# A graph layer's term rows: from one fp32 matmul to two fp32r matmuls of split operands

## The chip, the cores and the metric

The kernel runs on one core of a Trainium2 chip. The core has five engines with instruction streams of their own: TensorE (PE in the profile; its weight loads are PEld), VectorE (DVE), ScalarE (ACT), GpSimd (POOL) and SyncE (SP). They meet only at semaphores. The metric is the device time of one execution in microseconds; of several executions the median counts.

## The reference

One message-passing layer over a graph of 12500 nodes and 412500 edges sorted by destination:

```python
h = jnp.maximum(_layernorm(x, axis=-1), 0.0)
e_feat = jnp.concatenate([h[src], h[dst], edge_attr], axis=-1)
v = jax.nn.relu(e_feat @ W1 + b1) @ W2 + b2
x_cand = jax.ops.segment_max(v, dst, num_segments=num_nodes)
return x + jnp.maximum(x_cand, h[:, -32:])
```

x, h, edge_attr and the output have 32 columns, W1 is 96 by 64 and W2 is 64 by 32, all in float32.

## The kernel before

**Setup.** x is loaded into x_even and normalised to h, which goes to HBM as a table of rows for the gathers (L288, L293). For every node the part of the first layer that belongs to a destination, h times the middle third of W1, is made once and stored in HBM as term rows (node_terms L305, stores L406). dst is turned into per-chunk masks and positions (keep_rows, loc_rows); the loop of L899 to L927 writes differences of neighbouring dst into falls, which is a view of edge_hot, and reads them twice. The space of x_even is then reused for index tables, and x itself is loaded into it again, on SP's queue, ahead of the loop (L411, two DMAs of win_dmas: L299 and L303).

**Loop.** The edges run in 403 chunks of 1024, two chunks to a pair, 202 pairs. Every engine has a step(i, v) of its own for pair v. A chunk needs h[src] as 8 columns of 128 rows. 13 of the 16 columns of a pair are fetched by GpSimd, each with one indirect DMA that takes 128 row numbers from idx in SBUF and writes rows of h to feat (L517, up to 8 pairs ahead in a ring of 16 chunks; follow, L491, ties it to VectorE's progress 7 pairs behind). The other 3 are selected on chip: VectorE builds a one-hot (place_keys, L983), TensorE multiplies it with a table of h in two fp32r parts (select, L608, 14 matmuls of 448 columns), VectorE picks and reduces (take_selected, L994 and L1001, through sel_tmp).

For pair v, TensorE turns the features (L575), ScalarE copies them below the edge attributes in feat_t (L777), and first_layer adds two products for each chunk in PSUM: w1_blk with feat_t (L617) and the chunk's term rows with edge_hot (L619), both fp32. A chunk's edges fall into a window of 64 nodes, so its 128 term rows are one slot of term_ring, loaded by SP (load_terms, L336), and edge_hot is a one-hot of 128 by 512 that VectorE makes from the loaded locations (place_edges, L976). ScalarE rectifies (L758), TensorE applies W2 (second_layer, L628), ScalarE adds the bias (L786), VectorE takes a running maximum (scan, L965), TensorE turns it (L638), ScalarE and VectorE split it into two fp32r parts (L770 and L1018), TensorE picks the segment ends with a one-hot (L649), and VectorE folds them into best (keep_best, L1033).

**Order.** Each step is written out by hand. TensorE: turn the ends of pair v-2, turn the features of v, one select, pick the ends of v-2, second layer of v-1, first layer of v, two selects. ScalarE: rectify v-1, take_ends v-2, take_features v, add_bias v-1. VectorE: scan and place_ends of v-2, place_edges of v, take a selected column, split_ends v-2, take another, keep_best v-2, take a third. SP's queue loads keys, terms, masks and indices by groups of four chunks (group, L428); ScalarE's queue loads locations and attributes (load_rows). place_edges waits for the loads of its group (s_aux) and for the last matmul of the first layer of v-1 (hid_sum).

**End.** TensorE turns best, VectorE reduces it over four blocks (L1110) and takes the maximum with h (L1114), GpSimd adds x from x_even (L547, L549), SP stores (L299, L303).

## Time and profile before

| what | value |
|---|---|
| median of 3 runs | 3399.03 us (3394.15 to 3399.92) |
| the profiled execution, by itself | 3395.84 us |
| its span in the trace | 3394.0 us |
| mean granted TensorE clock | 0.976 |
| instructions | 50502 |
| HBM read and written | 250.01 and 11.62 MB |

The span runs from the first to the last instruction of the trace; 1.84 us of the execution's own time lie outside it. A group of instructions is named by the line of the kernel, the engine, the operation and its tiles, output first (term_ring, loc_ring and keep_ring are views of dst_rows and appear by that name; cent, h_even and the term rows' staging are views of best, the staging of the masks is feat_t). "Issue" is idle time in which an engine waited for nothing that the profile shows. The fp32 matmuls have two records for each matmul of the program, the fp32r ones have one. TensorE's matmuls are pipelined, so in the lists the durations of neighbours overlap; in the chain of waits they do not.

### The profile page before, as it was taken

What the parts mean: (1) busy time and instruction counts of PE and PEld (TensorE: products, weight loads), DVE (VectorE), ACT (ScalarE), POOL (GpSimd) and SP (SyncE); (2) the same over time, 40 slices, a digit from 0 to 9 for tenths busy, and PEclk for the clock granted to TensorE, in tenths of its full rate; (3) what the DMA queues carried; (4) which work ended last, traced back from release to release, by engine and by line L of the source; (5) the groups of instructions that cost most, each with busy time, mean ns of one, the idle gap of its engine ahead of it and who ended that gap; (6) DMA issues with size and microseconds to landing.
All of it is one profiled execution on the core that took longest, in us unless ns stands there. A gap on an engine that the chain in (4) does not pass through costs nothing.

```text
span 3394.0 us, 50502 instructions
## 1 busy us (share of the span) xinstructions
PE 3143.3 (93%) x14306; PEld 2377.7 (70%) x14306; DVE 2536.5 (75%) x4366; ACT 748.6 (22%) x1058; POOL 2533.3 (75%) x2651
## 2 busy tenths in 40 slices
PE   2699999999999999999999999999999999999996
PEld 1477777777777777676777777777776777777774
DVE  8387887887887777777777777776777777777776
ACT  5022222222222222222222222222222222222221
POOL 6777777777777777777777777777777777777774
PEclk9799999999999999999999999999999999999998
DMA  5623333333333333333333333333333333333331
GB/s 129 158 70 81 81 80 77 79 79 81 80 77 81 75 78 70 76 73 74 72 74 77 71 76 71 76 76 70 76 73 74 74 74 75 69 78 72 75 70 33
DMA packets 239673, 263.56 MB, mean 78 GB/s; under 512 B 80044, under 2 KB 193310, under 8 KB 233072
## 3 DMA queue, kind: packets, MB, share of 16 engines
q10 hardware_dynamic: 20790, 103.55, 12.3%
q1 hardware_dynamic: 134330, 115.08, 11.2%
q0 software_dynamic: 84352, 43.18, 10.5%
q14 instruction: 189, 1.55, 0.2%
q8 instruction: 12, 0.20, 0.0%
HBM read 250.01 MB, written 11.62 MB: 77 GB/s over the span
## 4 chain that ended last, share of the span: by engine, by line
POOL 46%; PE 29%; issue 15%; DVE 4%; DMA 3%; SPq 2%; POOLq 1%; DVEq 0%; ACT 0%
POOL feat L517 46%; PE ps_spare L608 16%; PE ps_hid L617 3%; PE ps_hid L619 3%; DMA feat<-h_rows,idx 2%; PE ps_picked L649 2%; PE ps_val L628 2%; PE ps_feat L575 1%; SPq L336 1%; PE ps_val L638 1%; DVE feat_t L919 1%; DVE sel_tmp L994 0%; POOLq L505 0%; SPq L303 0%; DVE best L1033 0%
## 5 line engine op out<-in xcount | busy, mean ns | idle before, releaser
L517 POOL DMA_INDIRECT feat<-h_rows,idx x2620 | 2516.5, 960 | 817.4 <-issue 790.2
L608 PE MATMUL ps_spare<-table,key_hot 128*128 128x448 f32 x8456 | 1942.7, 385 | 31.0 <-DVE key_hot L983 25.0
L608 PEld LDWEIGHTS ps_spare<-table,key_hot 128*128 128x128 f32 x8456 | 1616.0, 193 | 266.1 <-issue 127.6
L1033 DVE TENSOR_TENSOR best<-ps_picked,best 32x64 f32 x1612 | 356.1, 221 | 565.9 <-PE ps_picked L649 376.9
L983 DVE TENSOR_TENSOR key_hot<-key_ring,ps_iota 128x896 fp32r<-128x896 f32 x604 | 650.7, 1078 | 30.4 <-DMA key_ring<-key_rows 30.4
L617 PE MATMUL ps_hid<-feat_t,w_blk 128*128 128x512 f32 x806 | 432.7, 618 | 0.0
L994 DVE SCALAR_TENSOR_TENSOR sel_tmp<-off_place,offset,ps_spare 128x448 f32<-128x448 f32 x604 | 407.4, 675 | 12.3 <-PE ps_spare L608 9.3
L619 PE MATMUL ps_hid<-edge_hot,dst_rows 128*128 128x512 f32 x806 | 411.6, 592 | 0.0
L1001 DVE TENSOR_REDUCE feat<-sel_tmp 128x32 f32<-128x448 f32 x604 | 374.5, 620 | 20.8
L758 ACT ACTIVATE hidden<-ps_hid,b_col 128x1024 f32<-128x1024 f32 x202 | 225.4, 1116 | 606.3 <-PE ps_hid L619 606.3
L770 ACT CAST ends<-ps_val 128x512 fp32r<-128x512 f32 x202 | 118.2, 585 | 1020.7 <-PE ps_val L638 1015.7
L617 PEld LDWEIGHTS ps_hid<-feat_t,w_blk 128*128 128x128 f32 x806 | 136.8, 189 | 259.4 <-issue 259.3
L786 ACT ACTIVATE ps_val<-ps_val,b_col 128x512 f32<-128x512 f32 x202 | 133.5, 661 | 765.2 <-PE ps_val L628 765.2
L619 PEld LDWEIGHTS ps_hid<-edge_hot,dst_rows 128*128 128x128 f32 x806 | 153.1, 190 | 192.8 <-issue 192.8
L777 ACT COPY feat_t<-ps_feat 64x512 f32<-64x512 f32 x404 | 234.4, 580 | 176.1 <-PE ps_feat L575 173.7
L965 DVE TENSOR_TENSOR_SCAN running<-dst_rows,ps_val 128x512 f32<-128x512 bf16 x202 | 244.7, 1212 | 34.2 <-issue 34.2
L1018 DVE TENSOR_TENSOR ends<-ps_val,ends 128x512 fp32r<-128x512 f32 x202 | 139.3, 689 | 154.1 <-ACT ends L770 154.1
L575 PE MATMUL ps_feat<-ident,feat 128*128 128x128 f32 x806 | 138.7, 282 | 120.1 <-DMA feat<-h_rows,idx 120.1
L1009 DVE TENSOR_TENSOR end_hot<-ps_iota,end_all 128x1024 fp32r<-128x1024 f32 x202 | 241.7, 1196 | 0.0
L649 PE MATMUL ps_picked<-end_hot,ends 128*128 128x256 f32 x1612 | 225.0, 282 | 2.3 <-DVE ends L1018 2.3
L649 PEld LDWEIGHTS ps_picked<-end_hot,ends 128*128 128x128 f32 x1612 | 220.5, 190 | 8.3 <-DVE ends L1018 3.0
L628 PE MATMUL ps_val<-hidden,w_blk 128*64 128x512 f32 (+1 forms) x808 | 217.5, 617 | 0.0
(122 smaller groups left out, 770.8 us busy)
## 6 DMA issues: line engine op xcount, KB each, us to landing
dst_rows<-loc_rows ACTq DMA_DIRECT2D x98, 512.0 KB
feat_t<-attr_rows_in ACTq DMA_DIRECT2D x98, 512.0 KB
feat<-h_rows,idx POOLq DMA_INDIRECT x2620
key_ring<-key_rows SPq DMA_DIRECT2D x101, 384.0 KB, 3.4
dst_rows<-term_rows SPq DMA_DIRECT2D x404, 64.0 KB
dst_rows<-keep_rows SPq DMA_DIRECT2D x100, 256.0 KB
term_rows<-best SPq DMA_DIRECT2D x3, 1792.0 KB
idx<-src_cols_in SPq DMA_DIRECT2D x51, 32.0 KB
```

Source lines behind the costliest of these rows:

```text
L517: nc.gpsimd.indirect_dma_start(feat[:, slot, k, :], None, h_dram, bass.IndirectOffsetOnAxis(ap=idx[:, c % IDX, k:k + 1].bitcast(U32), axis=0),
L608: mm = pe.matmul(ps_sel[j % 2], key_hot[:, j % HOTS, g, :], table[half][:, g, :], start=(g == 0 and half == 0), stop=(g == SG - 1 and half ...
L617: pe.matmul(ps_hid[:, c, :], w1_blk[:], feat_t[:, slot, :], start=True, stop=False, skip_group_check=True)
L619: mm = pe.matmul(ps_hid[:, c, :], term_ring[:, slot, :], edge_hot[:, c, :], start=False, stop=True, skip_group_check=True)
L628: mm = pe.matmul(ps_val[HID * r:HID * r + HID, 0:n * 2 * P], w2_blk[:], hidden[:, 0:n, r, :], start=True, stop=True, skip_group_check=True)
L649: mm = pe.matmul(ps_picked[:, Q * WIN * c:Q * WIN * c + Q * WIN], ends[half][:, c, b, :], end_hot[:, c, Q * b:Q * b + Q, :].rearrange("p q ...
L965: nc.vector.tensor_tensor_scan(running[:, 0:n, :, :].rearrange("p c b n -> p (c b n)"), keep_ring[:, slot:slot + n, :].rearrange("p c n -> ...
L983: nc.vector.tensor_tensor(key_hot[:, j % HOTS, :, :], key_ring[:, j % (4 * SEL), :].unsqueeze(1).broadcast_to([P, SG, P]), key_place.unsqu ...
L994: nc.vector.scalar_tensor_tensor(out=sel_tmp[:].rearrange("p (f a) -> p f a", a=SA), in0=off_place[:].unsqueeze(1).broadcast_to([P, D, SA] ...
L1001: nc.vector.tensor_reduce(feat[:, c % UNROLL, k, :], sel_tmp[:].rearrange("p (f a) -> p f a", a=SA), AX.X, ALU.add).then_inc(S["sel_ready" ...
L1009: nc.vector.tensor_tensor(end_hot[:, 0:n, :, :].rearrange("p c k n -> p (c k) n"), iota_view[:, 0:n * COLS, :], (end_all[:, c:c + n, :] if ...
L1033: mm = nc.vector.tensor_tensor(col, ps_picked[D * q:D * q + D, to:to + WIN], col, ALU.max)
```

## The change

The one-hot edge_hot becomes fp32r. For each pair ScalarE copies the two slots of term rows into term_half[0], which rounds them to fp32r (round_terms, between rectify and take_ends), and VectorE subtracts that copy from the rows into term_half[1] (split_terms, straight after place_edges). TensorE multiplies both halves with edge_hot into the same PSUM sum, and first_layer waits for the split besides. round_terms waits for the loads of its group; split_terms waits for round_terms. To make room, sel_tmp and falls move into a part of x_even that was unused, falls in bf16, and so x is loaded again only behind the loop: after the last group SP waits for the last selected column and then issues the two DMAs. Ahead of the loop SP no longer waits for off_step, and it waits for key_out a few lines later.

```diff
--- before.py
+++ after.py
@@ -103,12 +103,12 @@
         key_hot = sb("key_hot", [P, HOTS, SG, P], F32R)
         key_ring = sb("key_ring", [P, 4 * SEL, P])
         offset = sb("offset", [P, NSEL])
-        sel_tmp = sb("sel_tmp", [P, SN])
         key_i = sb("key_i", [P, SG], I32)
         off_i = sb("off_i", [P, SA], I32)
         off_place = sb("off_place", [P, SA])
 
-        edge_hot = sb("edge_hot", [P, 2, 4 * P])
+        edge_hot = sb("edge_hot", [P, 2, 4 * P], F32R)
+        term_half = [sb(f"term_half{n}", [P, 2, P], F32R) for n in range(2)]
         end_hot = sb("end_hot", [P, 2, COLS, WIN], F32R)
         feat_t = sb("feat_t", [P, RING, 4 * P])
         hidden = sb("hidden", [P, 2, 2, 2 * P])
@@ -147,7 +147,6 @@
         term_rows = best[:, 0:2 * T * HID].rearrange("p (t k) -> p t k", k=2 * HID)
         term_stage = term_rows[:, :, HID:2 * HID]
         turned_h = [running[:, par, :, :] for par in range(2)]
-        falls = edge_hot[:].rearrange("p c e -> p (c e)")
         staged = [feat_t[:, 2 * n:2 * n + 2, :].rearrange("p a c -> p (a c)") for n in range(4)]
         loc_stage = staged[1].bitcast(BF16).rearrange("p (m e) -> p m e", m=2)
         keep_stage = staged[2].bitcast(BF16).rearrange("p (m q n) -> p m q n", m=2, q=Q)
@@ -165,6 +164,9 @@
         key_src = spare[:, NSB * P:2 * NSB * P].bitcast(I32).rearrange("p (b e) -> p b e", e=P)
         off_src = spare[:, 2 * NSB * P:2 * NSB * P + NSEL].bitcast(I32)
         off_key = spare[:, 2 * NSB * P + NSEL:2 * NSB * P + 2 * NSEL]
+        unused = 2 * NSB * P + 2 * NSEL
+        falls = spare[:, unused:unused + CE // 2].bitcast(BF16)
+        sel_tmp = spare[:, unused:unused + SN]
         any_dst = loc_ring[0:1, 0:2, :].rearrange("p r e -> p (r e)").bitcast(I32)
 
         ps_feat = pb("ps_feat")
@@ -188,7 +190,7 @@
         s_names = """const_ready root_ready blocks_ready w_in row_pad pads dst_in firsts_in x_win_in
             cent_done sq_done var_ready std_ready norm_step h_even_done h_stored
             base_step fall_done keep_staged end_staged half_ready end_turned end_kept loc_staged stage_pad zeros_ready term_stored
-            chunk_begun followed feat_turned feat_t_ready edge_hot_ready hid_sum hid_ready val_sum val_ready
+            chunk_begun followed term_hi_ready term_split feat_turned feat_t_ready edge_hot_ready hid_sum hid_ready val_sum val_ready
             best_half run_ready ends_turned ends_ready ends_split pick_ready best_done best_zero
             check_step worst_ready flag_turned flag_ready
             fin_turned fin_max fin_step out_ready out_done
@@ -406,9 +408,6 @@
                 sp.dma_start(term_dram[a * P:z * P, :].rearrange("(t p) k -> p t k", p=P),
                              term_rows[:, a:z, :]).then_inc(S["term_stored"], 16)
             sp.wait_ge(S["h_stored"], EVEN)
-            sp.wait_ge(S["key_out"], 16 * NSB)
-            sp.wait_ge(S["off_step"], 5)
-            win_dmas(sp.dma_start, x, x_even, False, 0, T, S["x_win_in"])
 
             sp.wait_ge(S["firsts_in"], 16)
             for n in range(2):
@@ -416,6 +415,7 @@
             sp.wait_ge(S["term_stored"], 16 * (1 + len(h_parts)))
             sp.wait_ge(S["check_step"], 2)
             sp.wait_ge(S["end_turned"], NB)
+            sp.wait_ge(S["key_out"], 16 * NSB)
             for n in range(2):
                 load_key(2 * SEL * n, n)
             for n in range(2):
@@ -443,6 +443,8 @@
             for g in range((NG - 2) // 8 * 8, NG - 2):
                 group(0, g)
 
+            sp.wait_ge(S["sel_ready"], SEL * (NP - 1) + 1)
+            win_dmas(sp.dma_start, x, x_even, False, 0, T, S["x_win_in"])
             sp.wait_ge(S["best_done"], 1)
             sp.wait_ge(S["flag_ready"], 1)
             with sp.If(sp.value_load(flag[0:1, 0:1], min_val=0, max_val=1)):
@@ -611,13 +613,15 @@
 
             def first_layer(i, v):
                 pe.wait_ge(S["edge_hot_ready"], i * UP + v + 1)
+                pe.wait_ge(S["term_split"], i * UP + v + 1)
                 pe.wait_ge(S["feat_t_ready"], i * UP + v + 1)
                 for c in range(wide(i, v)):
                     slot = (TWO * v + c) % RING
                     pe.matmul(ps_hid[:, c, :], w1_blk[:], feat_t[:, slot, :], start=True, stop=False,
                               skip_group_check=True)
-                    mm = pe.matmul(ps_hid[:, c, :], term_ring[:, slot, :], edge_hot[:, c, :],
-                                   start=False, stop=True, skip_group_check=True)
+                    for half in range(2):
+                        mm = pe.matmul(ps_hid[:, c, :], term_half[half][:, c, :], edge_hot[:, c, :],
+                                       start=False, stop=half == 1, skip_group_check=True)
                 mm.then_inc(S["hid_sum"], 1)
 
             def second_layer(i, v):
@@ -764,6 +768,12 @@
                     elif s < C:
                         load_rows(act, s, v // 2 % 2, min(FOUR, C - s))
 
+            def round_terms(i, v):
+                n, slot = wide(i, v), TWO * v % RING
+                if v % 2 == 0:
+                    act.wait_ge(s_aux[v // 2 % 2], i * (2 * AUX) + (v // 4 * AUX + AUX))
+                nc.scalar.copy(term_half[0][:, 0:n, :], term_ring[:, slot:slot + n, :]).then_inc(S["term_hi_ready"], 1)
+
             def take_ends(i, v):
                 n = wide(i, v)
                 act.wait_ge(S["ends_turned"], i * UP + v + 1)
@@ -789,6 +799,7 @@
             def step(i, v):
                 if later(i, v):
                     rectify(i, v - 1)
+                round_terms(i, v)
                 if later(i, v - 1):
                     take_ends(i, v - 2)
                 take_features(i, v)
@@ -976,6 +987,13 @@
                 nc.vector.tensor_scalar(edge_hot[:, 0:n, :], loc_ring[:, slot:slot + n, :], place[:, 0:1], None,
                                         ALU.is_equal).then_inc(S["edge_hot_ready"], 1)
 
+            def split_terms(i, v):
+                n, slot = wide(i, v), TWO * v % RING
+                dve.wait_ge(S["term_hi_ready"], i * UP + v + 1)
+                nc.vector.tensor_tensor(term_half[1][:, 0:n, :], term_ring[:, slot:slot + n, :],
+                                        term_half[0][:, 0:n, :].bitcast(F32), ALU.subtract
+                                        ).then_inc(S["term_split"], 1)
+
             def place_keys(i, j):
                 if j % (2 * SEL) == 0:
                     turn = j // (2 * SEL)
@@ -992,13 +1010,13 @@
                     dve.wait_ge(S["sel_ready"], i * (SEL * UP) + j)
                 dve.wait_ge(S["sel_sum"], i * (SEL * UP) + j + 1)
                 nc.vector.scalar_tensor_tensor(
-                    out=sel_tmp[:].rearrange("p (f a) -> p f a", a=SA),
+                    out=sel_tmp.rearrange("p (f a) -> p f a", a=SA),
                     in0=off_place[:].unsqueeze(1).broadcast_to([P, D, SA]),
                     scalar=offset[:, bass.ds(i * (SEL * UP) + j, 1)],
                     in1=ps_sel[j % 2].rearrange("p (f a) -> p f a", a=SA),
                     op0=ALU.is_equal, op1=ALU.mult).then_inc(S["sel_step"], 1)
                 dve.wait_ge(S["sel_step"], i * (SEL * UP) + j + 1)
-                nc.vector.tensor_reduce(feat[:, c % UNROLL, k, :], sel_tmp[:].rearrange("p (f a) -> p f a", a=SA),
+                nc.vector.tensor_reduce(feat[:, c % UNROLL, k, :], sel_tmp.rearrange("p (f a) -> p f a", a=SA),
                                         AX.X, ALU.add).then_inc(S["sel_ready"], 1)
                 if is_column(i, j + HOTS):
                     place_keys(i, j + HOTS)
@@ -1042,6 +1060,7 @@
                     scan(i, v - 2)
                     place_ends(i, v - 2)
                 place_edges(i, v)
+                split_terms(i, v)
                 for j in ahead[0:1]:
                     take_selected(i, j)
                 if later(i, v - 1):
```

## Rows read from the trace of the kernel before

**Rows 1.** Busy time of the engines, the page's first part.
```profile
PE 3143.3 (93%) x14306; PEld 2377.7 (70%) x14306; DVE 2536.5 (75%) x4366; ACT 748.6 (22%) x1058; POOL 2533.3 (75%) x2651
```

**Rows 2.** Chain that ended last, shares by engine and by line.
```profile
POOL 46%; PE 29%; issue 15%; DVE 4%; DMA 3%; SPq 2%; POOLq 1%; DVEq 0%; ACT 0%
POOL feat L517 46%; PE ps_spare L608 16%; PE ps_hid L617 3%; PE ps_hid L619 3%; DMA feat<-h_rows,idx 2%; PE ps_picked L649 2%; PE ps_val L628 2%; PE ps_feat L575 1%; SPq L336 1%; PE ps_val L638 1%; DVE feat_t L919 1%; DVE sel_tmp L994 0%; POOLq L505 0%; SPq L303 0%; DVE best L1033 0%
```

**Rows 3.** Line L517, the gathers: form and spread, then GpSimd's idle time before them.
```profile
L517 POOL DMA_INDIRECT feat<-h_rows,idx x2620: 940/944/5337, 29.4 to 3343.0; - x188
  issue: 790.2, 2593
```

**Rows 4.** Windows: stretch, length, busy (count) of PE, PEld, DVE, ACT, POOL; PEclk, DMA, GB/s.
```profile
400.00:600.00 200.00, 200.00 (x933) 152.57 (x932) 161.38 (x279) 44.51 (x65) 151.85 (x159) 1.00 0.35 81
2000.00:2400.00 400.00, 380.36 (x1711) 286.76 (x1710) 294.82 (x516) 85.03 (x122) 303.33 (x318) 0.97 0.33 74
```

**Rows 5.** Chain of waits in order of time: start, length, what.
```profile
199.95 0.86 PE ps_hid L619 x2
202.53 5.77 PE ps_spare L608 x28
217.59 5.77 PE ps_spare L608 x28
1202.83 7.29 DMA feat<-h_rows,idx
```

**Rows 6.** Timeline of the loop: start, length, engine, line; idle before in brackets.
```profile
1387.01 1.26 POOL L517 DMA_INDIRECT feat<-h_rows,idx  x1 [0.30 <-issue]
1387.40 0.74 DVE L976 TENSOR_SCALAR edge_hot<-dst_rows,place 128x1024 f32<-128x1024 bf16 x1
1615.38 0.75 DVE L976 TENSOR_SCALAR edge_hot<-dst_rows,place 128x1024 f32<-128x1024 bf16 x1
1615.71 1.23 POOL L517 DMA_INDIRECT feat<-h_rows,idx  x1 [0.30 <-issue]
1616.04 0.68 DVE L994 SCALAR_TENSOR_TENSOR sel_tmp<-off_place,offset,ps_spare 128x448 f32<-128x448 f32 x1
```

**Rows 7.** Timeline of the setup, GpSimd and VectorE.
```profile
42.51 1.41 DVE L927 SCALAR_TENSOR_TENSOR feat_t<-dst_rows,base,hidden 128x512 bf16<-128x512 int32 x2
43.59 1.15 POOL L517 DMA_INDIRECT feat<-h_rows,idx  x1 [0.30 <-issue]
43.84 5.71 DVE L902 TENSOR_TENSOR table<-best,table 128x3136 fp32r<-128x3136 f32 x1
45.04 5.34 POOL L517 DMA_INDIRECT feat<-h_rows,idx  x1 [0.30 <-issue]
```

**Rows 8.** Groups by form: count, busy and mean ns of one, idle before and releaser.
```profile
L976 DVE TENSOR_SCALAR edge_hot<-dst_rows,place 128x1024 f32<-128x1024 bf16 x201 | 154.8, 770 | 8.8 <-DMA dst_rows<-term_rows 7.7 <-PE ps_hid L619 1.2
L1018 DVE TENSOR_TENSOR ends<-ps_val,ends 128x256 fp32r<-128x256 f32 x1 | 0.4, 425 | 0.6 <-ACT ends L770 0.6
L1114 DVE TENSOR_TENSOR feat<-feat,h_win 128x448 f32<-128x448 f32 x1 | 0.6, 624 | 0.0
L770 ACT CAST ends<-ps_val 128x512 fp32r<-128x512 f32 x201 | 117.8, 586 | 1017.5 <-PE ps_val L638 1012.4 <-issue 5.1
```

**Rows 9.** Timeline of SP's queue ahead of the loop.
```profile
99.11 3.23 SPq L299 DMA_DIRECT2D x_even<-x_in  x1
102.39 10.37 SPq L303 DMA_DIRECT2D x_even<-x_in  x1
```

**Rows 10.** Timeline of the tail.
```profile
3335.64 0.62 DVE L1001 TENSOR_REDUCE feat<-sel_tmp 128x32 f32<-128x448 f32 x1
3343.00 0.94 POOL L517 DMA_INDIRECT feat<-h_rows,idx  x1 [0.30 <-issue]
3345.65 0.41 PE L575 MATMUL ps_feat<-ident,feat 128*128 128x128 f32 x2 [2.44 <-DMA feat<-h_rows,idx]
3370.57 2.08 POOL L549 TENSOR_TENSOR feat<-feat,x_even 128x896 f32<-128x896 f32 x1 [26.63 <-DVE feat L1114]
```

## The prediction, made before the changed kernel was run

> **What bounds the kernel now.** I began with the page's busy shares. TensorE shows 93% and GpSimd 75% [rows 1], which invites the reading that TensorE is the limit and that cheaper matmuls pay. The chain of waits says otherwise: nearly half of the span hangs on the gathers of L517, another 15% on "issue", and 29% on TensorE [rows 2]. So I looked at the gathers by themselves. There are 2620 of them, 13 for each pair of chunks; the first starts at 29.4 us, the last at 3343.0, and almost all the idle time of the queue is "issue", 790.2 / 2593 = 0.30 us each time [rows 3]. That is (3343.0 - 29.4) / 2619 = 1.265 us from one to the next, against 0.944 for the median one plus 0.30 of issue, 1.25. A queue that never waits longer than its own overhead is the bound from its first to its last instruction. GpSimd's slices confirm it: about 318 gathers in 400 us both early, when TensorE is busy all of the time, and late, when it is busy for 380 of 400 us [rows 4]. Early, TensorE has a backlog and its period is 15.06 us a pair (202.53 to 217.59) [rows 5]; GpSimd needs 13 x 1.26 = 16.4. TensorE works its backlog off by about 1200 us and from there on waits for gathers (the chain first shows one at 1202.83 [rows 5]). Whatever TensorE saves is therefore paid back in that waiting; the end is the last gather plus the tail of 3394.0 - 3343.9 = 50 us.
>
> What can lengthen a gather is thus the question. In the late slice the mean is 303.33 / 318 = 954 ns, 10 ns above the median, or 0.13 us a pair [rows 3, 4]. The timeline shows where it comes from: a gather that starts while VectorE runs L976 ends 0.81 us after L976 ends (1616.13 to 1616.94), and one that is near its end then ends 0.13 us after it (1388.14 to 1388.27) [rows 6]. So L976 holds a gather at two moments, about 0.12 us after its start and in its last 0.13 us. Its cost now is 0.13 x 202 pairs = 26 us of the span. In the setup an instruction with two SBUF inputs does so too, at the first moment alone: L902 runs from 43.84 to 49.55, and the gather of 45.04 takes 5.34 us and ends 0.83 after it; the gather of 43.59 finished inside L902 [rows 7].
>
> **The change, part by part.**
> *TensorE.* Per pair, 2 fp32 matmuls of L619, 0.86 us each, become 4 fp32r ones. No row has 512 columns of fp32r; the nearest is L608 with 448 columns, 5.77 / 28 = 0.206, so 0.206 x 512 / 448 = 0.236 (an estimate) [rows 5]. 1.72 - 0.94 = 0.78 us less a pair (a period of 14.3), 157 us in all, of which the loop keeps nothing, because the gathers cover it. In the tail only the last, single chunk counts: 0.4 us less.
>
> *ScalarE's rounding.* 256 elements a pair; a cast of 512 took 0.586 us, and before it ScalarE idles 1017.5 / 201 = 5.06 us [rows 8]. Nothing. Behind its wait for the loaded rows stand the casts for TensorE; the loads were issued two pairs before. Without the cover it would be at most 0.59 x 202 = 118 us.
>
> *VectorE's subtraction.* 256 elements with two SBUF inputs: 0.425 us, by the 256 form of L1018; L1114 with both inputs in SBUF took 0.624 for 448, no more per element [rows 8]. VectorE's own time has room (75% busy [rows 1]). Behind its new wait stand the take of a selected column, split_ends and keep_best; TensorE's pick waits for those, and TensorE has 16.4 - 14.3 = 2.1 us to give. The price is what it does to gathers. Bounds: nothing, or a full hold in every pair, 0.425 x 202 = 86 us. At a random place it would hold 0.425² / (2 x 1.25) = 0.07 us a pair, 15 us. But it is not at a random place, it comes straight behind L976 (the instruction now behind L976 starts 0.09 before its end [rows 6]), so it covers 0.425 - 0.09 = 0.33 us after that end. A gather released at its start by that end has 0.82 + 0.30 + 0.12 us before the next one is held-able again; one released at its end, 0.13 + 0.30 + 0.12 = 0.55; and one that would have ended 0.42 to 0.09 before L976's end is held by L976 itself. No gather is due in those 0.33 us, if the waiting one gets in first. It did so in the setup: released by the second L927 at 43.92, the gather of 43.59 ended 0.82 later, although L902 stood ready at 43.84 [rows 7]. I take 0 and keep 15 and 86 for the range. The Trainium skill, "SBUF — State Buffer", section "Who interferes with whom", infers that tensor_tensor leaves descriptor generation alone, since that needs the write side; by this the sum would be the same 0, but the trace disagrees, with 5.34 us behind L902 [rows 7]. The same section says that two SBUF inputs block a GpSimd instruction that reads SBUF; by this the change costs up to the bound above, and the trace agrees.
>
> *edge_hot as fp32r.* L976 keeps its 1024 elements and 0.77 us [rows 8]. If the other output type took it out of whatever holds the gathers: 26 us less; otherwise 0. I take 0. The Trainium skill, "VectorE: DVE Perf Modes", section "What auto-detection actually checks", makes the two-port mode a matter of places and counts, not of 4-byte types; by it 0 as well, and no run so far shows it.
>
> *The load of x.* Two DMAs leave SP's queue ahead of the loop, 3.23 + 10.37 = 13.6 us of issue [rows 9]; one wait (off_step) goes with them and one (key_out, long met) stays behind. The loads for the first chunks come up to 13.6 us sooner and TensorE starts sooner, but GpSimd began at 29.4 and does not wait: 0. The two DMAs pass every load of the loop on SP's queue. Their new wait ends with the last selected column, L1001 at 3335.64 + 0.62 = 3336.26 [rows 10]; behind it on SP only the flag and the output stores are queued. x is needed by GpSimd's L549 at 3370.57, 34 us later: covered, unless the 13.6 us of issue become 34. It does share the DMA engines with the last gathers: the last one landed 3345.65 - 3343.94 = 1.7 us after its issue [rows 10], one under loads was 7.29 us in the chain [rows 5]. So 0 to 5.6 us on the tail; the row of a gather under loads and the quiet one are equally near, I take the middle, 2.8.
>
> *falls and sel_tmp in x's space.* The same instructions on other addresses: 0. The setup's holds could move by a gather's start, a few us either way.
>
> **Sum:** 3394.0 - 0.4 + 0 + 0 + 2.8 = 3396.4 of span, 2.4 above the profiled execution, which stood 3.2 below the median of the runs shown: 3399.03 + 2.4 = 3401.4, I say 3402.
>
> **Rivals.**
> *Fused hold (slower, 16%).* At L976's end VectorE goes on with the subtraction before the waiting gather gets in. The point is that hand-over. L976 catches a start in at most 0.75 / 1.25 = 60% of the pairs; each then lasts 0.33 us more: 0.6 x 0.33 x 202 = 40, so 3441. Against it: the gather of 43.59.
> *Out of the shadow (slower, 6%).* If the subtraction has to wait for ScalarE and comes later than 0.5 us behind L976, the random price applies: 15 us, 3416.
> *Quieter L976 (faster, 7%).* -26 us plus 15 for the subtraction, now at a random place, plus 2.4: about 3391 down to 3375 where the subtraction costs nothing.
> *TensorE was the bound (faster, 3%).* -157 us, 3242. For it speaks 93%, against it the gap-free queue.
> *Clock (slower, 3%).* TensorE will idle more, and its granted clock, 0.97 late against 1.00 early [rows 4], may sink. It matters only below 14.3 / 16.4 = 0.87; at 0.85 it needs 16.8 us a pair, 0.4 x 202 = 81 us more, 3483.
> *fp32r is not quicker here (same, 3%).* Then the change does not do what it says, and TensorE's time, off the path, still moves nothing: 3402.
>
> **How the numbers follow.** 62% is left for the forecast, whose own range is 3390 to 3412: the tail's 0 to 5.6, and the holds of L976, which may fall a third more or less often when VectorE's place against the gathers shifts (26 / 3 = 9 us). About 0.2%, 7 us, is what a measurement of this kernel can tell from no change; of the 62 I put 45 within it, 12 above and 5 below. With the rivals: faster 5 + 7 + 3 = 15, same 45 + 3 = 48, slower 12 + 16 + 6 + 3 = 37. The range 3388 to 3441 takes in the fused hold's middle and leaves out the clock, the TensorE bound, half of the fused hold and part of the quieter L976, less than 2 in 10.
>
> **What would show it.** Right: L517 still has no wait but issue, mean about 0.960 us; TensorE's busy time falls by some 150 us and its waits for gathers grow by as much; its backlog, now worked off at 16.4 - 15.06 = 1.3 us in each of (1202.83 - 202.53) / 15.06 = 66 pairs [rows 5], goes at 2.1 us in 41 pairs and is gone near 800 instead of 1200 us; the tail is 50 to 56 us. Gathers held in pairs of 0.33 us longer than now, ending 0.82 behind the subtraction, mean the fused hold. No long gathers at L976 mean the quieter one. A span shorter by over 50 us would prove the bound wrong.

## The result, and the profile after

The changed kernel takes 3406.53 us (median of 9 runs, 3404.98 to 3409.15) against 3397.78 for the kernel before, run in turn with it (9 runs): ratio 1.0028 [1.0018, 1.0038], or 8.75 us slower. The forecast was 3402 in a range of 3388 to 3441, with 48% of the chance on "within 0.2%" and 37% on slower; 0.28% slower, clear of 1 by its interval, belongs to the second group. The profiled execution took 3405.85 us with a span of 3404.0; the one before had 3394.0, so there are 10.0 us of span to find.

The page of the changed kernel, busy shares and the chain's shares by engine, to be held against [rows 1, 2]:

```profile
PE 3027.2 (89%) x14306; PEld 2402.5 (71%) x14306; DVE 2590.5 (76%) x4568; ACT 821.2 (24%) x1260; POOL 2542.0 (75%) x2651
...
POOL 46%; PE 22%; issue 16%; DVE 7%; DMA 5%; DVEq 1%; SPq 1%; POOLq 1%; ACT 0%
```

TensorE lost 116 us of busy time, and GpSimd's part of the chain stands where it stood. The gathers' own line (L517 before, L519 now), form and spread first and then GpSimd's idle time before them, with TensorE's wait for them at the end, answers to [rows 3]:

```profile
L519 POOL DMA_INDIRECT feat<-h_rows,idx x2620: 940/944/5310, 29.2 to 3351.6; - x188
...
  issue: 784.2, 2573
...
  PE ps_feat L577: 240.7, 84
```

They start 0.2 us sooner and the last starts 8.6 us later. Their idle time is as it was, 817.3 us against 817.4, nearly all of it "issue". The tail behind the last one is 3404.0 - 3352.56 = 51.4 us instead of 50.1. So nearly all of the 10.0 us lies inside the row of 2620 gathers. The groups by form (count, busy and mean ns of one, idle before and releasers) say in what; the first line is the gathers' group before, the others are of the changed kernel, against [rows 8]:

```profile
L517 POOL DMA_INDIRECT feat<-h_rows,idx x2620 | 2516.5, 960 | 817.4 <-issue 790.2 <-DMA h_rows<-best 19.3 <-DVE feat L1001 5.8
L519 POOL DMA_INDIRECT feat<-h_rows,idx x2620 | 2525.2, 964 | 817.3 <-issue 784.2 <-DMA h_rows<-best 19.1 <-DVE feat L1019 7.3
...
L987 DVE TENSOR_SCALAR edge_hot<-dst_rows,place 128x1024 fp32r<-128x1024 bf16 x201 | 156.6, 779 | 7.8 <-DMA dst_rows<-term_rows 7.5 <-PE ps_hid L623 0.3
...
L993 DVE TENSOR_TENSOR term_half<-dst_rows,term_half 128x256 fp32r<-128x256 f32 x201 | 83.3, 414 | 0.7 <-ACT term_half L775 0.7
...
L775 ACT CAST term_half<-dst_rows 128x256 fp32r<-128x256 f32 x201 | 80.6, 401 | 73.3 <-DMA dst_rows<-term_rows 37.5 <-issue 35.8
```

The gathers' busy time is 2525.2 us; before it was 2516.5. The median gather is the same 944 ns, so the 8.7 us come from more or longer long ones; the experiments show that VectorE holds those. L987 is the old L976 and takes as long as it did; L993 (the split) and L775 (the rounding) are new.

TensorE's own course, the chain of waits in order of time, against [rows 5]:

```profile
195.31 5.77 PE ps_spare L610 x28
...
207.79 0.47 PE ps_hid L623 x2
...
209.57 5.77 PE ps_spare L610 x28
...
713.24 7.27 DMA feat<-h_rows,idx
```

Two fp32r matmuls of 512 columns take 0.47 us, the period in the backlog is 209.57 - 195.31 = 14.26 instead of 15.06, and the first gather that TensorE waits for stands at 713 instead of 1203. The windows (stretch, length, busy and count of PE, PEld, DVE, ACT, POOL, then PEclk, DMA, GB/s) against [rows 4]:

```profile
400.00:600.00 200.00, 198.71 (x974) 158.74 (x974) 171.13 (x307) 52.82 (x84) 152.01 (x158) 1.00 0.36 82
2000.00:2400.00 400.00, 362.52 (x1694) 288.36 (x1695) 298.80 (x531) 93.14 (x146) 303.38 (x318) 0.96 0.34 74
```

GpSimd fits 318 gathers into the late 400 us as before, while TensorE is busy for 18 us less of them.

### The profile page after: what moved, and what is told of

The parts are those of the page before. It is cut to its first block, busy times and chain, and to the rows that moved or that the text cites. A ratio compares the mean times of both kernels' runs of the same rounds, so it can differ in the third digit from the quotient of the medians.

```text
span 3404.0 us, 51098 instructions
## 1 busy us (share of the span) xinstructions
PE 3027.2 (89%) x14306; PEld 2402.5 (71%) x14306; DVE 2590.5 (76%) x4568; ACT 821.2 (24%) x1260; POOL 2542.0 (75%) x2651
## 4 chain that ended last, share of the span: by engine, by line
POOL 46%; PE 22%; issue 16%; DVE 7%; DMA 5%; DVEq 1%; SPq 1%; POOLq 1%; ACT 0%
POOL feat L519 46%; PE ps_spare L610 13%; DMA feat<-h_rows,idx 5%; PE ps_hid L620 2%; PE ps_picked L653 2%; PE ps_val L632 1%; PE ps_hid L623 1%; DVE best L1051 1%; DVE x_even L1012 1%; DVEq L1045 1%; PE ps_feat L577 1%; SPq L338 1%; DVE key_hot L1001 1%; DVE feat_t L930 1%; DVE feat L1019 1%
## 5 line engine op out<-in xcount | busy, mean ns | idle before, releaser
L519 POOL DMA_INDIRECT feat<-h_rows,idx x2620 | 2525.2, 964 | 817.3 <-issue 784.2
L610 PE MATMUL ps_spare<-table,key_hot 128*128 128x448 f32 x8456 | 1893.6, 380 | 33.1 <-DVE key_hot L1001 17.0
L610 PEld LDWEIGHTS ps_spare<-table,key_hot 128*128 128x128 f32 x8456 | 1640.0, 196 | 198.9 <-issue 24.3
L1012 DVE SCALAR_TENSOR_TENSOR x_even<-off_place,offset,ps_spare 128x448 f32<-128x448 f32 x604 | 407.5, 675 | 10.8 <-PE ps_spare L610 7.9
L623 PE MATMUL ps_hid<-edge_hot,term_half 128*128 128x512 f32 x806 | 413.7, 594 | 0.0
L1019 DVE TENSOR_REDUCE feat<-x_even 128x32 f32<-128x448 f32 x604 | 374.5, 620 | 20.8
L577 PE MATMUL ps_feat<-ident,feat 128*128 128x128 f32 x806 | 144.0, 284 | 240.9 <-DMA feat<-h_rows,idx 240.7
L623 PEld LDWEIGHTS ps_hid<-edge_hot,term_half 128*128 128x128 f32 x806 | 153.2, 190 | 193.1 <-issue 193.1
L577 PEld LDWEIGHTS ps_feat<-ident,feat 128*128 128x128 f32 x806 | 94.1, 144 | 262.6 <-DMA feat<-h_rows,idx 258.7
L976 DVE TENSOR_TENSOR_SCAN running<-dst_rows,ps_val 128x512 f32<-128x512 bf16 x202 | 244.6, 1211 | 35.0 <-issue 35.0
L632 PE MATMUL ps_val<-hidden,w_blk 128*64 128x512 f32 (+1 forms) x808 | 219.3, 621 | 0.0
```

Of the source, the lines that this page charges most:

```text
L519: nc.gpsimd.indirect_dma_start(feat[:, slot, k, :], None, h_dram, bass.IndirectOffsetOnAxis(ap=idx[:, c % IDX, k:k + 1].bitcast(U32), axis=0),
L577: mm = pe.transpose(ps_feat[:, to:to + P], feat[:, slot, Q * b:Q * b + Q, :].rearrange("p q d -> p (q d)"), ident[:])
L610: mm = pe.matmul(ps_sel[j % 2], key_hot[:, j % HOTS, g, :], table[half][:, g, :], start=(g == 0 and half == 0), stop=(g == SG - 1 and half ...
L623: mm = pe.matmul(ps_hid[:, c, :], term_half[half][:, c, :], edge_hot[:, c, :], start=False, stop=half == 1, skip_group_check=True)
L632: mm = pe.matmul(ps_val[HID * r:HID * r + HID, 0:n * 2 * P], w2_blk[:], hidden[:, 0:n, r, :], start=True, stop=True, skip_group_check=True)
L976: nc.vector.tensor_tensor_scan(running[:, 0:n, :, :].rearrange("p c b n -> p (c b n)"), keep_ring[:, slot:slot + n, :].rearrange("p c n -> ...
```

## The experiments

To size the holds I use the gathers' busy sum in each run. In e5 below, where no gather waits for VectorE in the loop, that sum is 2486.9; "held" is the excess over it. So held is 29.6 us before and 38.3 after, and the question is which part of the change adds the 8.7. Each sum is that of one execution. Two profiles of kernels that differ in nothing that touches the loop (before and e1) lie 1.7 us apart, but the 9 executions of before span 5.8 us of time, and the profiled one was the slowest of e11's and the fastest of e8's and e10's. So a few microseconds of difference are not read without the times beside them. The times are compared by ratio, each with before in the same round, since before's own median lay between 3395.32 and 3399.40 in the rounds.

| kernel | gathers' sum, us | held, us | ratio to before [95%] |
|---|---|---|---|
| before | 2516.5 | 29.6 | 1 |
| after | 2525.2 | 38.3 | 1.0028 [1.0018, 1.0038] |
| e1 before, x late | 2518.2 | 31.3 | 1.0011 [1.0002, 1.002] |
| e2 after, no split | 2524.6 | 37.7 | 1.003 [1.002, 1.0041] |
| e3 after, split later | 2538.9 | 52.0 | 1.0065 [1.0051, 1.0079] |
| e8 after, split first | 2528.5 | 41.6 | 1.0047 [1.0033, 1.006] |
| e7 after, fp32 matmul | 2515.3 | 28.4 | 0.9991 [0.9982, 1.0] |
| e11 after, chunk 1 fp32 | 2524.6 | see text | 1.0009 [1.0, 1.0018] |
| e12 after, one part | 2509.2 | 22.3 | 0.9985 [0.9976, 0.9994] |
| e9 before, edges later | 2514.0 | 27.1 | 0.9997 [0.9988, 1.0006] |
| e10 after, edges later | 2520.8 | 33.9 | 1.0022 [1.0012, 1.0032] |
| e4 after, place in PSUM | 2490.5 | 3.6 | 0.9926 [0.9912, 0.9939] |
| e5 before, place in PSUM | 2486.9 | 0 | 0.9904 [0.9889, 0.9919] |

**e1: the load of x alone.** In the kernel before, the two DMAs of x move behind the loop:

```diff
-            sp.wait_ge(S["off_step"], 5)
-            win_dmas(sp.dma_start, x, x_even, False, 0, T, S["x_win_in"])
...
+            sp.wait_ge(S["sel_ready"], SEL * (NP - 1) + 1)
+            win_dmas(sp.dma_start, x, x_even, False, 0, T, S["x_win_in"])
```

> The kernel before with one part of the change alone: x is loaded again behind the loop and not ahead of it. If the load's place is what costs in the tail, the last gather lands some 1.7 us later than before (3.4 instead of 1.7 us), the gathers themselves stay as they are (mean 960 ns, last start near 3343), and the time is 1 to 3 us above before (ratio 1.0003 to 1.001). If the load ahead of the loop had been holding the loop up, the time would fall by up to 13.6 us (ratio 0.996).

The tail of e1 in the timeline, against [rows 10]:

```profile
3344.71 0.94 POOL L517 DMA_INDIRECT feat<-h_rows,idx  x1 [0.30 <-issue]
...
3348.71 0.66 PE L575 MATMUL ps_feat<-ident,feat 128*128 128x128 f32 x2 [3.82 <-DMA feat<-h_rows,idx]
```

The last gather ends at 3345.65 and TensorE takes its rows at 3348.71, 3.06 us later; before it was 1.7. With a span of 3398.1 the tail is 52.5 us, 2.4 more than before. So the tail's term shows in the rows, and it leaves the gathers' sum where it was. The time, 0.1% slower, agrees but does not decide: e7 below has x late as well and comes out at 0.9991.

**e2: the split taken out.** VectorE no longer subtracts; TensorE waits for the rounding and multiplies the rounded half twice (the low part is left out):

```diff
-                split_terms(i, v)
...
-                        mm = pe.matmul(ps_hid[:, c, :], term_half[half][:, c, :], edge_hot[:, c, :],
+                        mm = pe.matmul(ps_hid[:, c, :], term_half[0][:, c, :], edge_hot[:, c, :],
```

> The changed kernel without VectorE's subtraction: both matmuls use the rounded half, so the low part of the term rows is left out. If the subtraction holds gathers (the fused hold or another), the gathers' mean falls back from 964 to 960 ns and the time by 8 to 9 us, to the level of before plus 1.4 us. If the extra hold belongs to the place at which edge_hot's instruction falls now that TensorE is quicker, the long gathers all end 0.82 or 0.13 us behind edge_hot's instruction as in the changed kernel, their sum stays 35 to 41 us, and the time stays within 3 us of 3406.

```profile
L519 POOL DMA_INDIRECT feat<-h_rows,idx x2620 | 2524.6, 964 | 817.3 <-issue 788.2 <-DMA h_rows<-best 19.1 <-DVE running L976 5.5
```

That is the gathers' group of e2: 2524.6 us, as with the split, and the time is as slow. **The subtraction is not what costs.**

**e3 and e8: the split out of its place.** In e3 it comes after the first selected column is taken, in e8 ahead of `place_edges`, that is of L987:

```diff
                 place_edges(i, v)
-                split_terms(i, v)
                 take_selected(i * UP + v, 0)
+                split_terms(i, v)
```

> The changed kernel with the subtraction one selected column later, some 2.2 us behind edge_hot's instruction and so out of its shadow. If the shadow is what makes it free, gathers now appear that end 0.82 us behind the subtraction, some 3 to 15 us in all, and the time rises by as much. If the subtraction cannot hold a gather wherever it stands, no gather ends 0.82 us behind it and the time stays within 3 us of 3406 (the place of edge_hot's instruction is not moved much). If it holds gathers already in the changed kernel, moving it changes little or makes it quicker.

> The changed kernel with the subtraction just ahead of edge_hot's instruction and not behind it. It then stands in no shadow: gathers that start in it are held till its end, and where edge_hot's instruction goes on before the waiting gather gets in, till the end of that, some 0.8 us more. If the waiting gather gets in at the hand-over, as in the setup, the price is 3 to 12 us over the changed kernel; if VectorE goes on, 20 to 60 us. If the subtraction's place does not matter, the time stays within 3 us of the changed kernel's.

In e3 held rises to 52.0. Sorted by whose end the long gathers end behind, 127 of them, with 10.0 us, end behind the split; in the changed kernel none does. The timeline of e3 shows how they meet:

```profile
2022.73 0.74 DVE L987 TENSOR_SCALAR edge_hot<-dst_rows,place 128x1024 fp32r<-128x1024 bf16 x1
2022.91 1.38 POOL L519 DMA_INDIRECT feat<-h_rows,idx  x1 [0.30 <-issue]
...
2025.63 0.42 DVE L993 TENSOR_TENSOR term_half<-dst_rows,term_half 128x256 fp32r<-128x256 f32 x1
2025.85 1.02 POOL L519 DMA_INDIRECT feat<-h_rows,idx  x1 [0.30 <-issue]
```

L987 ends at 2023.47 and lets a gather go, which ends at 2024.29. Two gathers later, 2.4 us behind that release, a gather starts inside the split (2025.63 to 2026.05) and ends at 2026.87, 0.82 after it. So the split does hold gathers where it can meet them. In the changed kernel it starts 0.08 us before L987's end and is over before the released gather's successor is due:

```profile
3328.45 0.74 DVE L987 TENSOR_SCALAR edge_hot<-dst_rows,place 128x1024 fp32r<-128x1024 bf16 x1
3328.85 1.16 POOL L519 DMA_INDIRECT feat<-h_rows,idx  x1 [0.30 <-issue]
3329.11 0.42 DVE L993 TENSOR_TENSOR term_half<-dst_rows,term_half 128x256 fp32r<-128x256 f32 x1
3330.32 0.94 POOL L519 DMA_INDIRECT feat<-h_rows,idx  x1 [0.31 <-issue]
```

The gather of 3328.85 ends at 3330.01, 0.82 after L987's end at 3329.19 and not 0.82 after the split's: the waiting gather got in first. e8 turns the order round; its timeline, where the split comes first:

```profile
2029.75 0.41 DVE L993 TENSOR_TENSOR term_half<-dst_rows,term_half 128x256 fp32r<-128x256 f32 x1
2029.96 1.02 POOL L519 DMA_INDIRECT feat<-h_rows,idx  x1 [0.30 <-issue]
2030.08 0.74 DVE L987 TENSOR_SCALAR edge_hot<-dst_rows,place 128x1024 fp32r<-128x1024 bf16 x1
```

The gather ends at 2030.98, 0.82 after the split's end at 2030.16, although L987 is listed from 2030.08 on: the same hand-over. (It also ends 0.16 behind L987, but the gathers that L987 holds at their end come 0.12 behind it.) Here 25 gathers end like this behind the split, with 3.7 us.

**e7: the quicker matmul alone taken back.** Everything else of the change stays, rounding and split too, but TensorE multiplies the fp32 rows once, as before:

```diff
-        edge_hot = sb("edge_hot", [P, 2, 4 * P], F32R)
+        edge_hot = sb("edge_hot", [P, 2, 4 * P])
...
-                    for half in range(2):
-                        mm = pe.matmul(ps_hid[:, c, :], term_half[half][:, c, :], edge_hot[:, c, :],
-                                       start=False, stop=half == 1, skip_group_check=True)
+                    mm = pe.matmul(ps_hid[:, c, :], term_ring[:, slot, :], edge_hot[:, c, :],
+                                   start=False, stop=True, skip_group_check=True)
```

> The changed kernel with TensorE's old fp32 matmul on the unsplit rows; the rounding, the subtraction and their waits are still there, but their results are not used. If the quicker TensorE is what moved edge_hot's instruction to worse places, the hold sum goes back to 28 to 33 us and the time to 3398 to 3402 on the scale where before is 3395 to 3398. If VectorE's or ScalarE's new work is what moved it, the hold sum stays near 38 and the time near 3406.

```profile
L519 POOL DMA_INDIRECT feat<-h_rows,idx x2620 | 2515.3, 960 | 817.9 <-issue 785.3 <-DMA h_rows<-best 19.8 <-DVE feat L1018 8.5
```

The gathers' group of e7 is back at 2515.3 and the time at that of before (ratio 0.9991). **It is TensorE's shorter work, the gain of the change, that lengthens the gathers.** x comes late and `falls` and `sel_tmp` lie in x's space in e7 too, so those are not it. e7 changes `edge_hot`'s type back as well, but the type is not it either: the loop's gathers that end 0.82 us behind `edge_hot`'s instruction are 104 before, 98 in e7, 128 in the changed kernel and 125 in e2, and in e11 and e12 below, both with the fp32r type, they are 100. The way that fits is that VectorE's step waits for TensorE's results, so that `edge_hot`'s instruction falls elsewhere against the gathers' cycle of 1.25 us.

**e11 and e12: how held goes with TensorE's work.** e11 keeps the fp32 matmul for the second chunk of each pair; e12 multiplies the rounded part alone, once (the low part is left out):

```diff
-                    for half in range(2):
-                        mm = pe.matmul(ps_hid[:, c, :], term_half[half][:, c, :], edge_hot[:, c, :],
-                                       start=False, stop=half == 1, skip_group_check=True)
+                    mm = pe.matmul(ps_hid[:, c, :], term_half[0][:, c, :], edge_hot[:, c, :],
+                                   start=False, stop=True, skip_group_check=True)
```

> The changed kernel with the first chunk of a pair through the two fp32r halves and the second through the old fp32 matmul: TensorE's period should be about 14.66 us, half way between 15.06 and 14.27. If the quicker TensorE moves the holds by making it wait for more gathers, the sum lies between 30 and 38 us and the time between before and the changed kernel. If it is a matter of how the period falls against the gathers' 1.25 us, the sum can lie anywhere from 25 to 45 us.

> The changed kernel with the rounded half alone multiplied, so the low part of the term rows is left out; the subtraction is still made. TensorE's period should be about 13.8 us. If a quicker TensorE means more hold, the sum is 38 us or more and the time at or above the changed kernel's. If the sum follows the period's place against the gathers, it can fall back towards 30 us. Under no theory does the time fall by what TensorE saves, 0.45 us a pair or 90 us.

e12's gathers' group, and from its chain the start of two pairs:

```profile
L519 POOL DMA_INDIRECT feat<-h_rows,idx x2620 | 2509.2, 958 | 817.4 <-issue 785.9 <-DMA h_rows<-best 19.2 <-DVE feat L1018 7.3
```
```profile
207.81 5.67 PE ps_spare L610 x28
...
221.54 3.64 PE ps_spare L610 x18
```

The period in the backlog is 221.54 - 207.81 = 13.73 us, the shortest of all, and held is 22.3, the least of the kernels that leave `place` in SBUF. So held does not simply grow as TensorE gets quicker: it is 27 to 31 with the fp32 matmul (before, e1, e7, e9), 38 with two fp32r ones (the changed kernel, e2), 22 with one. Which way a quicker TensorE moves it is not foretold by its sign. e11 is inconclusive on the sum: its profiled execution was the slowest of 11 (3406.74, the median is 3400.82) and had a median gather of 947 ns instead of 944, and 3 ns on 2620 gathers are 8 us of its 2524.6. Its time, 1.0009, lies between those of e7 and of the changed kernel.

The period itself is not what decides. From 1250 to 3200 us the pairs come at the gathers' pace in all three kernels: the trace has 119, 119 and 120 of `edge_hot`'s instruction in these 1950 us in before, the changed kernel and e12, one in 16.3 to 16.4. Yet most of the loss arises there. The windows of the gathers' line in the same three kernels (length, busy and count, then PEclk, DMA, GB/s):

```profile
1250.00:3200.00 1950.00, 1478.89 (x1547) 0.98 0.33 74
1250.00:3200.00 1950.00, 1480.06 (x1542) 0.97 0.33 74
1250.00:3200.00 1950.00, 1477.94 (x1550) 0.95 0.32 74
```

Five gathers fewer than before, at 1.26 us each, are 6.3 of the 8.7 us. VectorE's step follows TensorE in this stretch as well; its waits for TensorE's picks, before and after (total, times, longest):

```profile
DVE best L1033 <- PE ps_picked L649: 257.0, 101, 6.1
DVE best L1051 <- PE ps_picked L653: 390.5, 104, 7.2
```

How TensorE's shorter work then places `edge_hot`'s instruction was not found.

**e9 and e10: moving the instruction by hand.** In both kernels `place_edges` comes one selected column later (in e10 with the split behind it):

```diff
-                place_edges(i, v)
                 take_selected(i * UP + v, 0)
+                place_edges(i, v)
```

> The kernel before with edge_hot's instruction one selected column later in VectorE's step, nothing else changed. If the sum of holds is a matter of where this instruction falls against the gathers, it moves from 30 us to anything between 15 and 45 us, and the time moves by the same amount. If the holds are a fixed price of the instruction, the sum stays at 28 to 32 us and the time within 2 us of before.

> The changed kernel with edge_hot's instruction and the subtraction behind it both one selected column later. The subtraction stays in the shadow, so no gather should end 0.82 us behind it. If the sum of holds is set by where the instruction falls against the gathers, 2.2 us are 1.8 gather periods and the sum of 38 us changes by 4 us or more, the time with it. If only TensorE's period sets it, it stays at 36 to 40 us and the time within 2 us of the changed kernel's.

Both miss. e9 changes nothing that can be measured (0.9997); e10's held goes from 38.3 to 33.9, but in the fastest of its 9 executions, and its time, 1.0022 against 1.0028, is not apart from the changed kernel's. What fixes the moment is not VectorE's order alone.

**e4 and e5: the hold itself removed.** `place`, the scalar that `edge_hot` is compared with, goes to a free column of a PSUM bank, and the instruction becomes a tensor_tensor against it, in the changed kernel (e4) and in the one before (e5):

```diff
+        edge_place = ps_iota[:, WIN + SG:WIN + SG + 1]
...
-                nc.vector.tensor_scalar(edge_hot[:, 0:n, :], loc_ring[:, slot:slot + n, :], place[:, 0:1], None,
+                nc.vector.tensor_tensor(edge_hot[:, 0:n, :], loc_ring[:, slot:slot + n, :],
+                                        edge_place.unsqueeze(2).broadcast_to([P, n, ANY]),
```

> The changed kernel with edge_hot made by a tensor_tensor whose second input, the partition's place, lies in PSUM: 1024 elements at about 1.2 us instead of 0.78, one SBUF input, so by the theory it holds no gather. Then the 38 us of hold behind it go. The subtraction stands in no shadow any more and may hold gathers at its place for 0 to 15 us. Time 3368 to 3383, ratio to before 0.991 to 0.996, gathers' mean 944 to 950 ns. If holds were not what sets GpSimd's pace, or VectorE's 0.43 us more a pair became the limit, the time would stay at 3406 or rise.

> The kernel before with one edit: edge_hot is made by a tensor_tensor with the partition's place in PSUM, so that VectorE runs nothing in the loop that holds gathers. The 30 us of hold in the loop go: time 30 us below before, ratio 0.990 to 0.992, gathers' mean 948 ns or less. It should also lie some 6 us below the changed kernel with the same edit, by the 5.8 us that the subtraction held there, plus 1 to 2 us for the tail. If TensorE, at its 15.06 us a pair, were near the limit, less than 20 us would come.

e5's groups of the gathers and of the new instruction, and its timeline where the two overlap:

```profile
L518 POOL DMA_INDIRECT feat<-h_rows,idx x2620 | 2486.9, 949 | 817.3 <-issue 783.2 <-DMA h_rows<-best 19.1 <-DVE feat L1003 8.5
...
L977 DVE TENSOR_TENSOR edge_hot<-dst_rows,ps_iota 128x1024 f32<-128x1024 bf16 x201 | 243.3, 1210 | 8.7 <-DMA dst_rows<-term_rows 7.6 <-PE ps_hid L620 1.0
```
```profile
2007.01 1.21 DVE L977 TENSOR_TENSOR edge_hot<-dst_rows,ps_iota 128x1024 f32<-128x1024 bf16 x1
2007.24 0.95 POOL L518 DMA_INDIRECT feat<-h_rows,idx  x1 [0.30 <-issue]
```

A gather that starts inside the instruction takes its usual 0.95 us. The instruction is longer, 1.21 us instead of 0.77, and VectorE has that to give: the sum falls by 29.6 us, the span from 3394.0 to 3365.2, and the time by 1% (3366.3 us). **e5 beats both kernels.** With the same edit the changed kernel has 2490.5 and 3370.57 us, a ratio of 0.9926 against 0.9904. Its sum is 3.6 us above e5's, and 44 of its gathers are held by the split, which has lost its cover now that `edge_hot`'s instruction holds none (5.8 us, counted from the median gather). So even there the change brings nothing.

e4 also shows the split alone at the other moment, a gather's end:

```profile
676.03 0.94 POOL L520 DMA_INDIRECT feat<-h_rows,idx  x1 [0.30 <-issue]
676.47 0.42 DVE L995 TENSOR_TENSOR term_half<-dst_rows,term_half 128x256 fp32r<-128x256 f32 x1
```

The gather ends 0.08 us behind the split. Ten end like this, 0.03 to 0.11 us behind it, all in 0.94 to 0.95 us; L987 in the changed kernel stretched such gathers, those due 0.03 to 0.05 us behind its end to 1.01 to 1.03 us.

## Why the prediction was right, and where it was off

**The bound: right.** The gathers ran without a gap but their issue, before and after. Taking 0.80 us a pair off TensorE moved its waits for them from 120.1 us, in the line of before, to 240.7 and brought no time.

```profile
  PE ps_feat L575: 120.1, 64
```

**TensorE's term: right in size.** 0.47 us for two matmuls, 0.235 each, against the estimate of 0.236 from L608; the period fell by 0.80 (0.78 forecast), and the backlog was gone at 713 (800 forecast). The busy time fell by 116 us, not by 150. The mean granted clock went from 0.976 to 0.966 while TensorE paused more; by an estimate, 1% of 3027 us, that is 30 of the missing 34, but no run shows it by itself.

**Rounding and split at nothing: right, and for the reason given.** ScalarE's cast took 0.40 us of 0.59 allowed. The split took 0.414 (0.425 forecast), lay in the shadow of L987, and the waiting gather went first at the hand-over; no gather ended behind it. e2 shows the term to be 0, e3 that outside the shadow it is not (10.0 us behind the split itself, 13.7 in all, 15 forecast for a random place). The fused-hold rival fell by the same rows, the out-of-shadow rival did not arise. The section "Who interferes with whom" of the Trainium skill's "SBUF — State Buffer" infers that a tensor_tensor leaves descriptor generation alone; by that the split would hold no gather, and the 127 of e3 show that it does. But it held them near their start alone, and the ten of e4 that came to their end there went through. No run shows which of the two moments is the descriptor generation, so the inference itself is neither borne out nor refuted.

**The step that was mis-sized: the holds of `edge_hot`'s instruction, taken as unchanged at 26 us.** They were 29.6 us and became 38.3. The text gave "a third more or less often" when VectorE's place shifts, 9 us either way, and put that into the range rather than into the sum; 8.7 is what came. The third was taken from no row, so that the size fits is luck. The cause of the shift was named only as VectorE's place; e7 shows that TensorE's shorter matmuls bring it and e2 that the split does not. Sorted by where the gather stood, and counted from the median gather (which puts both sums some 3 us above held), those held near their start went from 104 (21.5 us) to 128 (31.0), those held at their end from 75 (11.3) to 41 (10.3): more catches at the dear moment. 128 of 202 pairs are 63%, above the "at most 60%" of the text. Which way it would go was not read from the trace of before, and I can't say it for another kernel now: e12 went the other way, and e9 and e10 did not move it as expected. What fixes the moment **stays open**.

**The type of `edge_hot`: right.** It held gathers as before; the quieter-L976 rival fell. The Trainium skill's "VectorE: DVE Perf Modes", section "What auto-detection actually checks", made the mode a matter of places and counts; the median of L987 is 745 ns, as of L976, so the runs agree.

**The tail: right in kind, a little under.** The end of the loop in the changed kernel's timeline:

```profile
3344.11 0.83 SPq L301 DMA_DIRECT2D x_even<-x_in  x1
3344.99 7.63 SPq L305 DMA_DIRECT2D x_even<-x_in  x1
...
3346.76 1.98 PE L632 MATMUL ps_val<-hidden,w_blk 128*64 128x512 f32 x4
...
3351.62 0.94 POOL L519 DMA_INDIRECT feat<-h_rows,idx  x1 [0.30 <-issue]
...
3355.93 0.41 PE L577 MATMUL ps_feat<-ident,feat 128*128 128x128 f32 x2 [3.41 <-DMA feat<-h_rows,idx]
```

The last gather landed 3.4 us after its end instead of 1.7: +1.7 where I took 2.8 out of 0 to 5.6. With the 0.4 us that the text took off for the quicker matmuls that makes 1.3, and the tail as a whole grew by 1.4; the 0.4 was not measured by itself. x itself was there in time. That is also where the clock shows: the four matmuls of L632, 1.08 us in the same place before, took 1.98, and the window 3340 to 3350 has a granted clock of 0.83 (before 1.00), so part of it ran at the lower of the two levels; just ahead TensorE had waited 2.52 us for gathers. What that costs the end was not measured by itself.

**The sum.** 8.7 in the gathers + 1.4 in the tail - 0.2 at the start = 9.9 of the 10.0 us; the sum had 0 + 2.4 + 0. So the change was forecast at some 3 us and cost 8.75; 3402 came nearer to 3406.53 than that because before had 3399.03 in the runs that the forecast started from and 3397.78 beside the changed kernel.

## What to carry to other kernels

When one queue runs without gaps, an edit that makes another engine quicker need not be free: it can shift the instructions that hold that queue, and the price came out with either sign here (8.7 us more in the changed kernel, 7.3 less in e12). Ask for the size of what can shift (here some 30 us of holds) and carry a share of it in the range, or better remove the hold: a second operand moved to PSUM made VectorE's instruction half as long again and the kernel 1% faster. A short instruction that also holds the queue was cheapest right behind one that already does. Moving columns of the selection from GpSimd's gathers to TensorE, which might turn TensorE's 0.80 us a pair into time, was not tried.

## What the runs showed of the hardware

- VectorE's next instruction did not win against a gather that waited: at the hand-over the gather went first (3328.85, 2029.96, and 43.59 in [rows 7]) and ended 0.82 us after the holder, though the next VectorE instruction was already listed.
- The tensor_scalar of `edge_hot` held gathers near their start and at their end (128 and 41 in the changed kernel). The tensor_tensor of the split, both inputs in SBUF, held them near their start alone (127 in e3); ten that came to their end at it in e4 took their usual 0.94 to 0.95 us.
- A tensor_tensor of 1024 elements with one input in PSUM held no gather in e5, in 1.21 us; the same comparison as a tensor_scalar from SBUF took 0.77 us and cost the gathers 29.6 us, the span 28.8.
- 512 columns of fp32r took 0.235 us, of fp32 0.86 [rows 5]: two fp32r matmuls cost 0.47, little more than half of one fp32 matmul.
